# Gathering the first phase's old key blocks during the key and value rounds, and reading the written blocks back to another place

**Profiler page.** How to read it: one execution, slowest core, us unless ns; L and a number is a source line. 1 busy time by engine, 2 the same in 40 slices (tenths; PEclk the granted TensorE clock), 3 DMA queues, 4 the chain that set the end, 5 groups by cost and what they waited for, 6 DMA issues and landing times.

```text
span 560.5 us, 11870 instructions
## 1 busy us (share of the span) xinstructions
PE 422.5 (75%) x3585; PEld 313.8 (56%) x3585; DVE 386.0 (69%) x1411; ACT 313.3 (56%) x945; POOL 195.6 (35%) x302
## 2 busy tenths in 40 slices
PE   0030599764676475878999978999978999978997
PEld 0030488643554353655775755775755675756676
DVE  6678189999679946576738676738676757676722
ACT  1030254413423266586776886776886786786761
POOL 5038446665354267421018521018521022221000
PEclk9999989977769886799999999999998999998999
DMA  4589977687998899985669962669960754250011
GB/s 134 61 211 402 385 224 247 245 239 305 395 417 300 317 284 248 276 144 137 222 111 287 292 142 65 227 123 271 301 139 19 268 104 118 37 127 4 1 38 38
DMA packets 147142, 110.77 MB, mean 198 GB/s; under 512 B 115379, under 2 KB 129379, under 8 KB 141704
## 3 DMA queue, kind: packets, MB, share of 16 engines
q1 hardware_dynamic: 129408, 52.60, 36.7%
q0 software_dynamic: 11728, 52.59, 26.1%
q10 hardware_dynamic: 5944, 4.84, 3.3%
HBM read 93.08 MB, written 43.02 MB: 243 GB/s over the span
## 4 chain that ended last, share of the span: by engine, by line
PE 44%; DMA 20%; ACT 10%; DVE 9%; issue 8%; POOL 3%; ACTq 3%; SPq 1%; POOLq 0%; DVEq 0%
PE bank L788 11%; PE bank L755 8%; PE bank L767 7%; PE bank L705 5%; DMA arena<-block_rows 4%; ACT ring L1352 3%; PE bank L719 3%; ACT small L1369 3%; PE bank L738 3%; DMA arena<-in_L_cond_k_blocks,slot_now 2%; ACTq L1212 2%; DMA arena<-merged_v,slot_now 2%; DMA arena<-v_keys 2%; DMA x_T<-ring 2%; ACT q_area L1362 2%
## 5 line engine op out<-in xcount | busy, mean ns | idle before, releaser
L589 POOL TENSOR_TENSOR ring<-mask_wide,cols 128x176 f32<-128x176 f32 x128 | 63.0, 494 | 176.9 <-DVE ring L1120 165.4
L1352 ACT ACTIVATE ring<-ring 128x176 f32<-128x176 f32 x192 | 82.8, 432 | 71.1 <-DVE ring L1120 71.1
L1120 DVE CUSTOM_DVE_ANT_0 ring<-bank,ring 128x176 f32<-128x176 f32 x192 | 55.1, 337 | 64.5 <-PE bank L755 64.5
L1142 DVE TENSOR_SCALAR ring<-ring 128x176 f32<-128x176 f32 x256 | 81.1, 358 | 4.5
L767 PE MATMUL bank<-ident,ring 128*88 128x128 f32 x512 | 75.3, 289 | 0.5
L767 PEld LDWEIGHTS bank<-ident,ring 128*88 128x88 f32 x512 | 55.1, 128 | 20.3 <-issue 14.7
L755 PE MATMUL bank<-arena,qT_ph 32*64 32x176 f32 x1024 | 56.2, 336 | 5.3 <-DVE ring L1120 2.5
L644 PE MATMUL bank<-wqkv,ring 128*128 128x256 f32 x128 | 34.1, 413 | 26.5 <-ACT ring L1255 26.5
L788 PE MATMUL bank<-ring,arena 88*64 88x128 f32 x512 | 36.1, 283 | 22.3 <-ACT small L1369 16.2
L788 PEld LDWEIGHTS bank<-ring,arena 88*64 88x64 f32 x512 | 28.6, 139 | 36.2 <-ACT q_area L1362 25.9
L755 PEld LDWEIGHTS bank<-arena,qT_ph 32*64 32x64 f32 x1024 | 33.9, 137 | 23.0 <-issue 10.8
(11 more groups left out here) (218 smaller groups left out, 867.6 us busy)
## 6 DMA issues: line engine op xcount, KB each, us to landing
arena<-v_keys SPq DMA_DIRECT2D x128, 88.0 KB
v_keys<-arena SPq DMA_DIRECT2D x36, 256.0 KB, 4.0
block_rows<-arena POOLq DMA_DIRECT2D x3, 2048.0 KB, 8.7
arena<-block_rows POOLq DMA_DIRECT2D x3, 2048.0 KB, 13.3
x_T<-ring SPq DMA_DIRECT2D x16, 256.0 KB, 2.3
q_T<-ring SPq DMA_DIRECT2D x16, 256.0 KB, 7.2
qT_ph<-q_T SPq DMA_DIRECT2D x8, 512.0 KB, 4.3
xT_ph<-x_T SPq DMA_DIRECT2D x16, 256.0 KB, 3.3
```

Of the source, the lines that this page charges most:

```text
L589: g.tensor_tensor(masks[b % 8], mask_wide[:, bass.ds(at, KEYS)], cols[:, 15:16].broadcast_to([P, KEYS]), op=ALU.add).then_inc(S["mask_read ...
L1120: v.tensor_tensor_reduce(out=shifted[b % 4][:, j, :], in0=bank[j][:, KEYS * i:KEYS * i + KEYS], in1=masks[b % 8], scale=-1.0, scalar=3.0e3 ...
L1142: v.tensor_scalar(normed[b % PR][:, j, :], probs[b % PR][:, j, :], p_inv[:, 2 * b + j:2 * b + j + 1], 1.0, ALU.mult, ALU.mult).then_inc(S[ ...
L1352: s_.activation(probs[b % PR][:, j, :], shifted[b % 4][:, j, :], ACT.Exp, scale=-1.0, bias=neg_max[:, 2 * b + j:2 * b + j + 1], accum_out= ...
```

**Timings so far.**

- median of 3 runs (lowest, highest): 563.19 us (561.2, 565.9)
- the profiled execution: time, span: 562.26 us, 560.5 us
- mean granted TensorE clock: 0.936
- busy: PE, DVE, ACT, POOL: 422.5, 386.0, 313.3, 195.6 us
- chain that ended last: PE, DMA, ACT, DVE, issue: 44%, 20%, 10%, 9%, 8% of the span

**Reference program.**

```python
x = x + L0(x, itok_B_1_198, w0)             # per-sequence 32x32 matrix
q, k, v = x @ Wq.T, x @ Wk.T, x @ Wv.T      # q, k: rms norm, rope
k_blocks = k_blocks.at[blk, :, off, :].set(k)
v_blocks = v_blocks.at[blk, :, off, :].set(v)
k_all, v_all = k_blocks[block_tables], v_blocks[block_tables]
scores = where(in window of 128, q @ k_all * SCALE, -inf)
x = x + (softmax(scores) @ v_all) @ Wo.T
x = x + x @ W.T + adapter(x)                # low rank, per sequence
x = x + L3(x, itok_B_0_7, w3) + bias        # per-sequence 32x32 matrix
```

**Change tried.**

- The list of old blocks (k_slots[0]) is made in round 6 of the first half from read_blk itself. It no longer marks written blocks, so nothing of an old gather is skipped in any phase; the merged gather overwrites.
- GpSimd sends and fetches this list in rounds 5 and 7 and gathers the old keys of phase 0 in rounds 9, 11 and 13, straight into k_raw.
- So that k_raw (arena 0 to 6144) stays free, written blocks are read back to 6144 to 18432, and their spread copies go to new places, some inside the area read back: with this come waits between the two spreading engines.
- After the read-back the order on GpSimd is: merged keys, then, when merged_v has landed, old values, then merged values. Before, it was old keys, old values, merged keys, merged values.

```diff
+        rows_back = arena[:, 6144:18432].rearrange("p (j e) -> p j e", j=WS)
+        rows_back_kv = arena[:, 6144:18432].rearrange("p (j o n e) -> p j n o e", j=WS, o=BLK, n=2)
+        new_k = [arena[:, at:at + ROW_B] for at in (18432, 22528, 8192)]
+        new_v = [arena[:, at:at + ROW_B] for at in (20480, 6144, 10240)]
...
+            def send_list(n):
+                pool.wait_ge(S["k_listed"], n + 1)
+                pool.dma_start(k_slots[n].rearrange("(b e) -> b e", e=RSP), r_int[:, RSP * n:RSP * n + RSP]).then_inc(S[f"slots_out{n}"], 16)
+
+            def fetch_list(n):
+                pool.wait_ge(S[f"slots_out{n}"], 16)
+                pool.dma_start(slot_idx[:, :, 3 * n:3 * n + 3],
+                               k_slots[n].rearrange("(h p u) -> p h u", p=P, u=3)).then_inc(S[f"slots_back{n}"], 16)
+
+            def gather_one(dst, src, slots, n, u, done):
+                g.indirect_dma_start(dst, None, src, bass.IndirectOffsetOnAxis(ap=slots[:, 3 * n + u:3 * n + u + 1], axis=0),
+                                     bounds_check=(CACHE, NW)[n] - 1, oob_is_err=False).then_inc(S[done], 16)
...
+                if r == 5:
+                    send_list(0)
+                if r == 7:
+                    fetch_list(0)
+                if r in (9, 11, 13):
+                    if r == 9:
+                        pool.wait_ge(S["slots_back0"], 16)
+                    gather_one(k_raw[:, (r - 9) // 2].rearrange("p g o d -> p (g o d)"), k_by_block, slot_idx[:, 0, :], 0, (r - 9) // 2, "k_orig_in")
...
-            pool.wait_ge(S["dve_tab"], 2)
-            for n in range(2):
-                pool.dma_start(k_slots[n].rearrange("(b e) -> b e", e=RSP), r_int[:, RSP * n:RSP * n + RSP]).then_inc(S["slots_out"], 16)
+            send_list(1)
             pool.wait_ge(S["rows_out"], 16 * TILES)
             for j in range(WS):
-                pool.dma_start(rows_all[:, j, :], block_rows_by_b[j]).then_inc(S[f"rows_in{j}"], 16)
...
+                pool.dma_start(rows_back[:, j, :], block_rows_by_b[j]).then_inc(S[f"rows_in{j}"], 16)
+            fetch_list(1)
             pool.wait_ge(S["wtr_done"], NWT)
             for j in range(WS):
                 pool.wait_ge(S[f"rows_in{j}"], 16)
-                g.tensor_copy(blk_v[:, j, :].rearrange("p (g o d) -> p g o d", g=G, o=BLK),
-                              rows_kv[:, j, 1, :, :].rearrange("p o (g d) -> p g o d", g=G)).then_inc(S["v_spread"], 1)
+                if j:
+                    pool.wait_ge(S["k_spread"], j)
+                g.tensor_copy(new_v[j].rearrange("p (g o d) -> p g o d", g=G, o=BLK),
+                              rows_back_kv[:, j, 1, :, :].rearrange("p o (g d) -> p g o d", g=G)).then_inc(S["v_spread"], 1)
                 pool.wait_ge(S["v_spread"], j + 1)
-                pool.dma_start(merged_v.rearrange("(b j) e -> j b e", j=WS)[j], blk_v[:, j, :]).then_inc(S["merged_v_out"], 16)
-            pool.wait_ge(S["slots_back"], 32)
-            pool.wait_ge(S["k_spread"], WS)
...
+                pool.dma_start(merged_v.rearrange("(b j) e -> j b e", j=WS)[j], new_v[j]).then_inc(S["merged_v_out"], 16)
+            pool.wait_ge(S["slots_back1"], 16)
...
             g.tensor_copy(slot_now[:, :], slot_idx[:, 0, :]).then_inc(S["slots_now"], 1)
             pool.wait_ge(S["slots_now"], 1)
-            for u in range(3):
-                gather_keys(0, u)
-            for u in range(3):
-                gather_values(0, u)
             pool.wait_ge(S["k_orig_in"], 16 * 3)
             pool.wait_ge(S["merged_k_out"], 16 * WS)
             for u in range(3):
                 gather_keys(1, u)
+            pool.wait_ge(S["merged_v_out"], 16 * WS)
+            for u in range(3):
+                gather_values(0, u)
             pool.wait_ge(S["v_orig_in"], 16 * 3)
-            pool.wait_ge(S["merged_v_out"], 16 * WS)
             for u in range(3):
                 gather_values(1, u)
...
+            def list_slots(n, t):
+                v.tensor_copy(r_int[:, RSP * n:RSP * n + RSP].rearrange("p (q u) -> p q u", u=3),
+                              t.rearrange("p (u q) -> p q u", u=3)).then_inc(S["k_listed"], 1)
...
+                if r == 6:
+                    list_slots(0, read_blk)
...
-            link(v.tensor_scalar(r_hit, read_w, 0.5, None, ALU.is_gt))
-            link(v.scalar_tensor_tensor(r_a, r_hit, float(BIG), read_blk, ALU.mult, ALU.add))
             link(v.tensor_scalar(r_hit, read_w, 0.5, float(BIG), ALU.is_lt, ALU.mult))
             link(v.scalar_tensor_tensor(r_b, read_w, -1.0, r_hit, ALU.add, ALU.add))
...
+            list_slots(1, r_b)
...
             def spread_keys(j):
                 act.wait_ge(S[f"rows_in{j}"], 16)
...
+                if j == 2:
+                    act.wait_ge(S["v_spread"], 1)
+                s_.activation(new_k[j].rearrange("p (g o d) -> p g o d", g=G, o=BLK),
+                              rows_back_kv[:, j, 0, :, :].rearrange("p o (g d) -> p g o d", g=G), ACT.Copy).then_inc(S["k_spread"], 1)
                 act.wait_ge(S["k_spread"], j + 1)
...
+                act.dma_start(merged_k.rearrange("(b j) e -> j b e", j=WS)[j], new_k[j]).then_inc(S["merged_k_out"], 16)
```

More of the change, by code:

```diff
@@ L162, in build @@
         r_hit = small[:, 2568:2580]
-        r_a = small[:, 2584:2596]
         r_b = small[:, 2600:2612]
@@ L239, in build @@
             qms_done qsqrt_done dve_q q_ready qtr_done qt_ready qt_out0 qt_out1 qt_out2 qt_out3 blk_in0 blk_in2
-            merged_k_out merged_v_out slots_out slots_back q_in0 q_in1 x1_unit0 x1_unit1
+            merged_k_out merged_v_out slots_out0 slots_out1 slots_back0 slots_back1 k_listed q_in0 q_in1 x1_unit0 x1_unit1
             k_orig_in k_merged_in v_orig_in v_merged_in v_stored v_stored0 v_part0 v_part1 v_part2 v_part3 slots_now k_sorted0 k_sorted1 ktr_done ktr_moved0 ktr_moved1 mask_ready s_done shifted_done exp_done inv_done norm_done pt_done pt_moved av_done
@@ L542, in _ @@
                 pool.wait_ge(S[f"rows_in{j}"], 16)
-                g.tensor_copy(blk_v[:, j, :].rearrange("p (g o d) -> p g o d", g=G, o=BLK),
-                              rows_kv[:, j, 1, :, :].rearrange("p o (g d) -> p g o d", g=G)).then_inc(S["v_spread"], 1)
+                if j:
+                    pool.wait_ge(S["k_spread"], j)
+                g.tensor_copy(new_v[j].rearrange("p (g o d) -> p g o d", g=G, o=BLK),
+                              rows_back_kv[:, j, 1, :, :].rearrange("p o (g d) -> p g o d", g=G)).then_inc(S["v_spread"], 1)
                 pool.wait_ge(S["v_spread"], j + 1)
-                pool.dma_start(merged_v.rearrange("(b j) e -> j b e", j=WS)[j], blk_v[:, j, :]).then_inc(S["merged_v_out"], 16)
-            pool.wait_ge(S["slots_back"], 32)
-            pool.wait_ge(S["k_spread"], WS)
-            def gather_one(dst, src, n, u, done):
-                g.indirect_dma_start(dst, None, src, bass.IndirectOffsetOnAxis(ap=slot_now[:, 3 * n + u:3 * n + u + 1], axis=0),
-                                     bounds_check=(CACHE, NW)[n] - 1, oob_is_err=False).then_inc(S[done], 16)
+                pool.dma_start(merged_v.rearrange("(b j) e -> j b e", j=WS)[j], new_v[j]).then_inc(S["merged_v_out"], 16)
+            pool.wait_ge(S["slots_back1"], 16)
             def gather_keys(n, u):
-                gather_one(k_raw[:, u].rearrange("p g o d -> p (g o d)"), (k_by_block, merged_k)[n], n, u, ("k_orig_in", "k_merged_in")[n])
+                gather_one(k_raw[:, u].rearrange("p g o d -> p (g o d)"), (k_by_block, merged_k)[n], slot_now, n, u, ("k_orig_in", "k_merged_in")[n])
             def gather_values(n, u):
-                gather_one(v_raw[:, u], (v_by_block, merged_v)[n], n, u, ("v_orig_in", "v_merged_in")[n])
+                gather_one(v_raw[:, u], (v_by_block, merged_v)[n], slot_now, n, u, ("v_orig_in", "v_merged_in")[n])
             g.tensor_copy(slot_now[:, :], slot_idx[:, 0, :]).then_inc(S["slots_now"], 1)
             pool.wait_ge(S["slots_now"], 1)
-            for u in range(3):
-                gather_keys(0, u)
-            for u in range(3):
-                gather_values(0, u)
             pool.wait_ge(S["k_orig_in"], 16 * 3)
@@ L1268, in spread_keys @@
                 act.wait_ge(S[f"rows_in{j}"], 16)
-                s_.activation(blk_k[:, j, :].rearrange("p (g o d) -> p g o d", g=G, o=BLK),
-                              rows_kv[:, j, 0, :, :].rearrange("p o (g d) -> p g o d", g=G), ACT.Copy).then_inc(S["k_spread"], 1)
+                if j == 2:
+                    act.wait_ge(S["v_spread"], 1)
+                s_.activation(new_k[j].rearrange("p (g o d) -> p g o d", g=G, o=BLK),
+                              rows_back_kv[:, j, 0, :, :].rearrange("p o (g d) -> p g o d", g=G), ACT.Copy).then_inc(S["k_spread"], 1)
                 act.wait_ge(S["k_spread"], j + 1)
-                act.dma_start(merged_k.rearrange("(b j) e -> j b e", j=WS)[j], blk_k[:, j, :]).then_inc(S["merged_k_out"], 16)
```

(1 more changed line is left out.)

**Predicted.** One chain, from read-back through gathers to merged values stored and loaded as vK, sets the time where the change acts. Some 4 us gained, against about 1 us for the rounds, sums to 3 to 4 us off: 559.5 us, range 554.0 to 566.0.

**After the run.** New time over old: 1.0656, so slower.

The changed kernel takes 601.42 us (median of 4 runs, 598.34 to 602.41) against 563.38 us (median of 4 runs of the kernel before); the ratio is 1.0656, 95% interval 1.0614 to 1.0699. It is slower by some 38 us. The span of the profiled execution is 599.4 us, the mean granted TensorE clock 0.894, before 0.936. TensorE is busy for 425.2 us, before 422.5, so nearly all of the longer span is waiting.

The account below looks back on a forecast made before the run.

Parts of the forecast that it names:

- the price of the unskipped gathers: Next phase's old gathers beside value loads: twice 3.02 MB at 240 GB/s, up to 12 us; half delaying gives near 570 us; slower 0.11.
- 4 us gained on the value chain: Chain ahead of phase 0's value loads: merged values land near 188 us against 192.04, some 4 us, by removing the old-key gather.
- The merged stores were to land near 162 us: After the read-back: merged stores, issued by 154.8 us, should land near 162 us, and old value gathers start only then.
- The merged keys and old values were to take 16 us: Behind the merged stores: six gathers of some 4.5 MB at about 300 GB/s end near 178 us.
- The merged values were to land near 188 us: End of the gathers before phase 0: merged values, alone in the queue, land near 188 us against 192.04, an estimate.
- the value loads, which were to start 2 to 5 us sooner: SyncE before phase 0: value loads, at 205.43 us before, start 2 to 5 us sooner, capped by the query loads.
- The query loads started near 201 us as forecast: SyncE's query loads wait for the last q_T store (203.64 us before); with value stores done earlier it may land near 201 us.
- The forecast that the keys gain nothing: VectorE sorts the keys at 195.52 us, behind its own rounds; beyond 5.96 us TensorE waits for scores instead.

**Why the prediction was wrong.**

The prediction was 559.5 us, with 554 to 566 for the range; the kernel took 601.42 us.

**The main cause.** The change makes the list of old blocks before it is known which of them have been written, so no old gather skips anything, in any phase. 1986 blocks of 8 KB, 16.27 MB, are fetched and then overwritten. Dropping the skip alone from the kernel before made it 6.6% slower (601.25 us, ratio 1.0662), just like the change (1.0656); giving the skip back to all old gathers of the changed kernel but the early one made it equal to the kernel before (ratio 1.0023, interval 0.9985 to 1.0060).

**How the bytes cost time.** Not by the chain ahead of phase 0: with the skip kept in all later gathers, whole old values there cost 0.8% by the ratios (2.1 us by the medians), with intervals that overlap, and did not move TensorE's first value matmul (226.69 us against 226.77). The gathers for phases 1 to 3 run in the phase before, beside the value loads that TensorE waits for. Until the first of these matmuls the loads' queue had 39.5% of the DMA while the gathers skipped and 16.0% when they did not, and moved 174 packets per us instead of 340. The first value matmul came at 246.42 us instead of 224.93. With the same bytes, but the gathers for phase 1 begun after that matmul, it came at 221.16 us and the kernel took 584.38 us (ratio 1.0369); some of the gain went again, as the moved gathers met the next value loads in the same phase. In phase 1 four load issues held SyncE for 30.77 us instead of 11.82, the output stores behind them went late, and ScalarE waited 13.9 us in all for output buffers, which it had not done before. The kernel was 22.1 us late at the start of phase 1, lost 9.5 us more in phase 1 and 7.3 in phase 2, and nothing in phase 3, in which no gather runs. Part of the 9.5 us goes with a lower clock: after a wait of 5.8 us behind the late store TensorE's granted clock read 0.50 in 350 to 360 us, and from one query load to the next in that phase TensorE was busy 80.3 us at a mean of 0.93, before 76.5 us at 1.00.

The Trainium skill's "DMA: Bandwidth & Descriptors" (Queues, rings and completion order) says that each DMA engine takes the queues that have work in turn, a packet at a time. The trace agrees in kind: in 213 to 246 us the gather queue's packets averaged 6.0 KB (9.46 MB in 1584) and the loads' 136 B (0.78 MB in 5735), and the shares of time were 76.2% and 16.0%. Whether the turns were strict it does not show: the counts differ by 3.6 times, but no row tells when both queues had work, or whether a packet of the profile is one such turn.

**The step that failed: the price of the unskipped gathers.** The prediction named this way to slower and gave it a chance of 0.11. It left it out of its sum, and as a price took the window 205 to 225 us alone, where the software queue had moved 3.02 MB, doubled that, and let half of 12 us count. Three things were mis-sized. The skipped part was 65% (1986 of 3072 blocks), so the bytes of the old gathers nearly tripled, and the queue moved 9.46 MB, not 6, beside the first loads. The gathers run in three phases, and only one was counted: 21.5 of the 38.9 us between the spans were lost by the first value matmul, the other 17.4 us behind it, nearly all in phases 1 and 2. And transfer time was added up where the loss is a share: while the gathers last, the loads run at half their rate, and they are what TensorE waits for.

**The second step that failed: 4 us gained on the value chain.** The merged stores were to land near 162 us; the last landed at 168.84 us, 13.4 us after its issue, while the DMA was busy all through 154 to 170 us even without the old gathers (its share read 1.01, before 1.02). The merged keys and old values were to take 16 us and took 20.3 (166.37 to 186.65 us). The merged values were to land near 188 us and landed at 199.80, and the value loads, which were to start 2 to 5 us sooner, started 7.0 us later. With the skip kept, the time from the last block read back to the merged values landed was 40.4 us, against 40.0 before: the old-key gather left the chain, and waiting for the merged stores, then gathering the old values alone, took its place. With no gain on that chain, the early gather had nothing to show.

**What held, in part by luck.** The query loads started near 201 us as forecast (201.24), but not for the reason given: the value stores that were to finish earlier finished later. From run to run this start lay anywhere from 198.44 us (old values of phase 0 whole, later gathers skipping) to 207.06 us (skip kept), and here it did not matter, as the value loads waited for the value stores until 212.40 us. The forecast that the keys gain nothing held: VectorE began to sort them at 196.45 us instead of 195.52, behind its rounds.

**What to carry to other kernels.**

A skipped entry of an indirect gather is bandwidth saved for whoever runs beside it; before a list is made earlier and without its marks, count the bytes that it will fetch over the whole kernel, not in the stage that is being mended. Price background traffic by what it does to the share of the transfer that the critical engine waits for, in every stage where the two meet. When a transfer is taken out of a chain, look for what the next step must wait for in its place; here that wait was as long.

**What was not expected of the hardware.**

Loads in small packets (136 B on average in the changed kernel) and gathers of 8 KB blocks met on the same DMA engines: the loads ran at 646 packets per us with hardly a gather beside them, 340 beside gathers that skip, 174 beside gathers that do not. A load packet itself took about as long in all three (17, 19 and 15 ns, an estimate: the queue's share times the window times 16 engines, over its packets), so by this estimate the loads got fewer turns, not slower ones. A skipped entry keeps a packet in the count (147142 in both kernels) but moves hardly any bytes: the 16.26 MB between the kernels are the 1986 blocks whole.
